# Routing logits with experts across tokens, reordered flag and weight steps, and ten extra turns before the first expert block

### Which function is being tuned?

```python
x_flat = layernorm(x).reshape(-1, 512)          # 2048 tokens
router_logits = x_flat @ gate_w.T               # 8 experts
top_w, sel = jax.lax.top_k(router_logits, 2)
top_w = softmax(top_w, axis=-1)
tw = zeros((2048, 8)).at[tok_ids, sel].add(top_w)
# every expert: h = silu(x @ gate_proj.T) * (x @ up_proj.T); out = h @ down_proj.T, weighted by tw
```

### What was edited?

The logits of batches 0 to 2 are made with the gate weights as the stationary side (128 x 8) and 512 tokens moving, into one bank as experts by tokens; ScalarE copies that to SBUF, and four turns bring it back to tokens by experts. Batch 3 keeps the old way. The four turns of the limits go ahead of batch 2's product; `limits` on VectorE goes ahead of batch 2's logits, and the row statistics of batch 3 behind its ranking. All counts follow batch 3's logits. The weights of all batches are scaled in one pass, which stands in front of `dve_tokens`; `dve_weights` stands behind it. ScalarE's order changes with it. In the expert layer ten turns of the identity, which nothing reads, are put between the turn of the first rows and the first product. The diff, without the constructor's two semaphores and one tile and the same reordering in the fallback:

```diff
+    def pe_logits_across(self, pe, c):
+        if c == 0:
+            pe.wait_ge(self.gw_ready, 1)
+        else:
+            pe.wait_ge(self.lgT_done, c)
+        pe.wait_ge(self.x_copied[c], TB)
+        for d in range(DC):
+            ins = pe.matmul(self.LG[0:E, :], self.gw_centred[:, d, :], self.x_t[c % 2][:, d, :], start=(d == 0),
+                            stop=(d == DC - 1))
+        ins.then_inc(self.lt_done, 1)
+
+    def act_logits(self, act, c):
+        act.wait_ge(self.lt_done, c + 1)
+        if c >= 1:
+            act.wait_ge(self.lg_done, c)
+        act.copy(self.lgT[:, :], self.LG[0:E, :]).then_inc(self.lgT_done, 1)
+
+    def pe_logits_back(self, pe, c):
+        if c >= 2:
+            pe.wait_ge(self.lg_made, c - 1)
+        pe.wait_ge(self.lgT_done, c + 1)
+        for i in range(TB):
+            ins = pe.transpose(self.LT[c % 2][:, E * i:E * i + E], self.lgT[:, P * i:P * i + P], self.ident[0:E, 0:E])
         ins.then_inc(self.lg_done, 1)
...
-    def dve_scale(self, chain, c):
+    def dve_scale(self, chain):
 
         dve, link = chain.eng, chain.link
-        s = slice(TB * c, TB * c + TB)
-        dve.wait_ge(self.exped, c + 1)
-        link(dve.tensor_tensor(self.ex[:, s, :], self.keep[:, s, :], self.ex[:, s, :], ALU.mult))
-        link(dve.tensor_reduce(self.den[:, s], self.ex[:, s, :], AX.X, ALU.add))
-        link(dve.reciprocal(self.den[:, s], self.den[:, s]))
-        dve.tensor_tensor(self.tw[:, s, :], self.ex[:, s, :], self.den[:, s].unsqueeze(2).broadcast_to([P, TB, E]),
-                          ALU.mult).then_inc(self.scaled, 1)
+        dve.wait_ge(self.exped, B)
+        link(dve.tensor_tensor(self.ex[:, :, :], self.keep[:, :, :], self.ex[:, :, :], ALU.mult))
+        link(dve.tensor_reduce(self.den[:, :], self.ex[:, :, :], AX.X, ALU.add))
+        link(dve.reciprocal(self.den[:, :], self.den[:, :]))
+        link(dve.tensor_tensor(self.tw[:, :, :], self.ex[:, :, :], self.den[:, :].unsqueeze(2).broadcast_to([P, T, E]),
+                               ALU.mult))
...
     def dve_places(self, chain):
...
-        for c in range(B - 1):
-            self.dve_scale(chain, c)
         dve.wait_ge(self.counted, 1)
...
                 turn_batch(0)
                 pe.wait_ge(y_made, T)
-                lo.pe_logits(pe, 0)
+                lo.pe_logits_across(pe, 0)
                 turn_batch(1)
-                lo.pe_logits(pe, 1)
+                lo.pe_logits_back(pe, 0)
+                lo.pe_logits_across(pe, 1)
                 turn_batch(2)
-                lo.pe_logits(pe, 2)
-                rank.pe_count(pe, 0)
+                lo.pe_logits_back(pe, 1)
                 pe.wait_ge(bounds_ready, 1)
                 for j in range(4):
                     ins = pe.transpose(BOUNDS[:, P * j:P * j + P], per_part[:, j:j + 1], ident[:, :])
                 ins.then_inc(bounds_turned, 1)
+                lo.pe_logits_across(pe, 2)
                 turn_batch(3)
+                lo.pe_logits_back(pe, 2)
                 lo.pe_logits(pe, 3)
+                rank.pe_count(pe, 0)
                 for c in range(1, B):
                     rank.pe_count(pe, c)
                 rank.pe_index(pe)
...
                 copy_batch(0)
                 act.wait_ge(wsum_made, 1)
+                lo.act_logits(act, 0)
                 copy_batch(1)
                 norm_batch(0)
+                lo.act_logits(act, 1)
+                copy_batch(2)
                 rank.act_exp(act, 0)
-                copy_batch(2)
+                lo.act_logits(act, 2)
+                copy_batch(3)
                 norm_batch(1)
                 rank.act_exp(act, 1)
-                copy_batch(3)
                 norm_batch(2)
                 norm_batch(3)
                 rank.act_exp(act, 2)
...
                 for c in range(B):
-                    if c >= 2:
+                    if c == B - 2:
                         stats(c)
-                    if c == B - 1:
                         limits()
                     lo.dve_logits(dve, c)
                     rank.dve_choose(chain, c)
+                stats(B - 1)
                 rank.dve_places(chain)
-                rank.dve_scale(chain, B - 1)
+                rank.dve_scale(chain)
+                rank.dve_tokens(chain)
                 rank.dve_weights(chain)
-                rank.dve_tokens(chain)
...
             turn_rows(0, 1)
+            for _ in range(10):
+                pe.transpose(HB[:, 0:P], ident[:, :], ident[:, :])
             pe.wait_ge(x_lo_done, 1)
             pe.wait_ge(gu_lo, 1)
             product(GATE, 0, slice(0, 1), 0).then_inc(gate_done, 1)
```

More of the change, by code:

```diff
@@ L181, with __init__ @@
     XN, BANKS = 8, 3
-    def __init__(self, sb, sem, outer, dram, x_t, turn_banks, GS, LT):
+    def __init__(self, sb, sem, outer, dram, x_t, turn_banks, GS, LT, LG=None):
         self.dram, self.rt, self.X, self.ident, self.negh = dram, outer["route"], outer["X"], outer["ident"], outer["negh"]
         self.x_t, self.turn_banks, self.GS, self.LT = x_t, turn_banks, GS[:, 0:E], LT
+        self.LG = LG
+        if LG is not None:
+            self.lgT = sb("lgT", [E, N])
+            self.lgT_done, self.lt_done = sem("lgT_done"), sem("lt_done")
         self.gw = sb("gw", [P, DC, E])
@@ L284, in pe_logits @@
         ins.then_inc(self.lg_done, 1)
+    def pe_logits_across(self, pe, c):
[19 more added lines that the diff above has]
+            ins = pe.transpose(self.LT[c % 2][:, E * i:E * i + E], self.lgT[:, P * i:P * i + P], self.ident[0:E, 0:E])
+        ins.then_inc(self.lg_done, 1)
     def dve_logits(self, dve, c):
@@ L345, in __init__ @@
         self.IDX, self.TAB, self.LAST = idx_bank[:, 0:2 * REAL], tab_bank[0:1, 0:P], tab_bank[0:1, P:2 * P]
-        self.const, self.index_made, self.scaled = sem_("const"), sem_("index_made"), sem_("scaled")
+        self.const, self.index_made = sem_("const"), sem_("index_made")
         self.shifted, self.exped, self.kept, self.summed = (sem_(n) for n in ("shifted", "exped", "kept", "summed"))
@@ L445, in dve_weights @@
         link(ins)
-        dve.wait_ge(self.scaled, B)
         for at in (self.low, self.high):
@@ L670, in gat_rows @@
         lo = Logits(sb, sem, outer, dram, [c_raw[:, :, :], w_raw[:, 1:, :]], HBANK[0:Logits.BANKS],
-                    FBANK[0], FBANK[1:3])
+                    FBANK[0], FBANK[1:3], FBANK[0])
         rank = Rank(sb, sem, outer, lo, HBANK[3], HBANK[0], HBANK[1], outer["route"]["got"],
```

### What did one profiled run look like?

The page is one execution under the profiler, slowest core; times in us unless marked ns, Lnnn a source line. Parts: engine busy times, 40 slices in busy tenths (PEclk is TensorE's granted clock), DMA queues, the critical chain, the costliest instruction groups (busy, mean ns, idle before and its releaser), DMA issues.

```text
span 1031.5 us, 15385 instructions
## 1 busy us (share of the span) xinstructions
PE 967.9 (94%) x4811; PEld 828.7 (80%) x4811; DVE 650.9 (63%) x1449; ACT 392.4 (38%) x698; POOL 332.3 (32%) x417
## 2 busy tenths in 40 slices
PE   4999829999999999979999999999999999999997
PEld 3889818999988888858788888888888888888885
DVE  7988653442342553574897886858858857565446
ACT  4875434453443543342333442432423314222121
POOL 0356024664456753733220310322212310101020
PEclk8997559999999999999999999999999999999999
DMA  8477319886678744376374516563353552645551
GB/s 338 170 145 172 123 53 345 283 295 230 210 281 288 268 152 124 114 250 217 126 234 184 163 59 227 204 215 123 85 191 142 185 168 77 189 141 171 193 151 54
DMA packets 67761, 189.26 MB, mean 183 GB/s; under 512 B 8016, under 2 KB 8144, under 8 KB 66448
## 3 DMA queue, kind: packets, MB, share of 16 engines
q0 software_dynamic: 38064, 117.20, 36.3%
q1 hardware_dynamic: 29600, 70.89, 19.3%
HBM read 140.09 MB, written 50.60 MB: 185 GB/s over the span
## 4 chain that ended last, share of the span: by engine, by line
PE 73%; DVE 6%; issue 2%; DMA 2%; POOL 1%; ACT 1%; DVEq 0%; ACTq 0%; POOLq 0%
PE ps L79 23%; PE ps L81 23%; PE ps L80 23%; PE ps L1738 1%; PE ps L2098 1%; PE ps L1766 1%; DMA moe_rows<-xn_scratch,moe_index 1%; DVE raw L2788 1%; DMA w_scratch<-pre 1%; POOL dn_w_lo L1687 1%; DVE raw L2804 1%; DVE gu_w_lo L1921 1%; DVE logits L2450 0%; DVE f_x_lo L2463 0%; POOL pre L1693 0%
## 5 line engine op out<-in xcount | busy, mean ns | idle before, releaser
L79 PE MATMUL ps<-f_x_lo,f_w 128*128 128x512 f32 (+1 forms) x524 | 202.4, 386 | 3.5 <-DVE raw L1543 1.7
L81 PE MATMUL ps<-f_x_hi,f_w 128*128 128x512 f32 (+1 forms) x524 | 201.7, 385 | 0.0
L80 PE MATMUL ps<-f_x_hi,f_w 128*128 128x512 f32 (+1 forms) x524 | 201.6, 385 | 0.0
L1537 ACT ACTIVATE moe_rows<-ps 128x512 f32<-128x512 f32 x64 | 38.1, 596 | 219.4 <-PE ps L81 219.3
L79 PEld LDWEIGHTS ps<-f_x_lo,f_w 128*128 128x128 f32 x524 | 98.5, 188 | 23.8 <-DVE f_x_lo L2463 2.4
L81 PEld LDWEIGHTS ps<-f_x_hi,f_w 128*128 128x128 f32 x524 | 98.5, 188 | 19.5
L80 PEld LDWEIGHTS ps<-f_x_hi,f_w 128*128 128x128 f32 x524 | 98.6, 188 | 19.2
L79 PE MATMUL ps<-gu_w_lo,m_xT_hi 128*128 (+1 forms) x312 | 105.9, 340 | 7.9 <-issue 5.3
L1543 DVE TENSOR_TENSOR raw<-moe_rows,ps 128x512 f32<-128x512 f32 x64 | 43.9, 685 | 108.9 <-PE ps L81 104.0
L79 PE MATMUL ps<-f_w,kv_c_hi 128*128 128x512 f32 x256 | 101.9, 398 | 2.3 <-DVE x L2823 2.3
L80 PE MATMUL ps<-gu_w_hi,m_xT_lo 128*128 (+1 forms) x312 | 102.1, 327 | 0.0
(11 more groups left out here) (379 smaller groups left out, 2030.7 us busy)
## 6 DMA issues: line engine op xcount, KB each, us to landing
f_w<-w_scratch POOLq DMA_DIRECT2D x48, 1024.0 KB, 6.2
f_w<-w_scratch POOLq DMA_DIRECT2D x48, 512.0 KB, 5.5
w_scratch<-pre POOLq DMA_DIRECT2D x24, 768.0 KB, 5.1
raw<-in_moe_gu SPq DMA_DIRECT2D x32, 352.0 KB, 4.4
y_scratch<-m_y SPq DMA_DIRECT2D x39, 256.0 KB, 3.0
pre_raw<-in_ffn SPq DMA_DIRECT2D x24, 384.0 KB, 6.2
raw<-in_moe_dn SPq DMA_DIRECT2D x24, 256.0 KB, 4.6
x<-in_x SPq DMA_DIRECT2D x4, 1024.0 KB, 11.7
```

Of the source, the lines that this page charges most:

```text
L79: eng.matmul(out, lhs_hi, rhs_lo, start=start, stop=False)
L80: eng.matmul(out, lhs_lo, rhs_hi, start=False, stop=False)
L81: return eng.matmul(out, lhs_hi, rhs_hi, start=False, stop=stop)
L1537: act.activation(sg[:, k % 2, :], self.gate_bank(n, r), ACT.Silu).then_inc(self.silu, 1)
```

### How long did it take before?

| What | Before |
|---|---|
| time, median of three runs | 1032.19 us |
| time of the profiled execution | 1033.53 us |
| its span | 1031.5 us |
| TensorE busy | 967.9 us, 94% of the span |
| VectorE busy | 650.9 us, 63% |
| ScalarE busy | 392.4 us, 38% |
| GpSimd busy | 332.3 us, 32% |
| share of TensorE in the chain that ended last | 73% |

### What happened to the run time?

New time over old: 0.9962, so close to no change.

The changed kernel takes 1031.74 us (median of 20 runs, 1028.33 to 1035.33); the kernel before, run beside it, 1036.11 us (median of 20, 1030.76 to 1042.45). The ratio is 0.9962, 95% interval 0.9945 to 0.9979: faster by 0.38%, some 4 us, where 1021 us and 11 us less had been forecast. The profiled execution took 1031.45 us, its span is 1029.4 us. Single executions of either kernel lie several us apart, and each trace is one of them: the traced execution of the kernel before took 1033.53 us, 2.6 us under its median of 20. So the traces show where time goes, stretch by stretch, and the medians what the change is worth.

The account below looks back on a forecast made before the run. The routing was taken as bound by TensorE at half clock, and the kernel behind the entry by TensorE; about 10 us up to the token list and about 1 us at the entry gave 1032.2 - 11 = 1021 us, between 1017 and 1030.

Parts of the forecast that it names:

- the 9.5 us for the routing: Routing: VectorE's first step behind the counts was to come at about 115.5 us instead of 125.0, 9.5 us earlier.
- the claim that nothing would be lost later: Behind the expert entry: TensorE bounds the kernel there, so the 11 us gained before should last to the end.
- The clock holds.: Routing: long streams with short gaps should hold TensorE's clock at full until batch 3, saving about 12 us on TensorE.
- The estimate of 4.0 us for the new product: Routing: a batch's logits as 8 instructions of 512 moving columns, put at 4.0 us at full clock, 7.3 at half.
- The 12 us that TensorE was to save on batches 1 to 3: Routing: logits and turns of batches 1 to 3 at full clock save about 12 us; VectorE takes part back.
- VectorE's first step behind the counts (the first step of the places) 9.5 us earlier: End of the routing's counts: this step at about 115.5 us instead of 125.0, with VectorE's rankings, statistics and limits nearly on end.
- The token list 0.8 us sooner.: Behind the places: with tokens ahead of weights, the list follows the index product at once, about 0.8 us sooner.
- About 1 us at the entry: Entry to the experts: ten turns in the wait for split weights bring the clock's rise about 2 us forward, worth about 1 us.
- Behind the entry TensorE bounds the kernel, so the gain lasts.: Experts and after: with TensorE as the bound, the 11 us should last, giving 1021 us.
- The other side, at 1035 us,: Routing some 5 us longer as 8 stationary columns lose the clock, less 2 us for tokens and entry; no separate chance given.

### Why was the prediction right about the clock and wrong in the time?

The main cause of the measured gain, some 4 us (0.38%, between 0.21 and 0.55%), is TensorE's clock in the routing. Logits with 512 moving columns kept it at the full level of 2.4 GHz. With the old products of 8 moving columns put back, and all else of the change kept, the clock fell in the first logits, stayed at half (1.2 GHz) for 71.7 us, and the kernel took 1038.47 us against 1038.66 before (ratio 0.9993, 0.9959 to 1.0028). The forecast of 11 us less failed on two steps: a mis-sized term, the 9.5 us for the routing, and the claim that nothing would be lost later. The time forecast of 1021 us was also some 4 us too low at its start, as it went down from a median of three runs, 1032.2 us, where 20 runs gave 1036.11.

- *The clock holds.* Right. A batch's logits took 3.59 us and its turns 1.99 us; before, the logits of batches 1 and 2 took 6.83 us and the turns up to 3.65 us. The estimate of 4.0 us for the new product was near. The forecast that TensorE does no less work, so that the gain must come from the clock, held too: at the full clock the old product took 3.71 us. The 12 us that TensorE was to save on batches 1 to 3 came to 10.2 us, less 1.2 us for three turns back to tokens by experts. The Trainium skill's page "TensorE: Matmul & The Clock Gate" (Part 1: The HAM clock gate) says that the lower clock is the default and that activity releases it. The changed kernel's trace fits that in so far as the clock rose only once TensorE streamed again in the experts, at 151.2 us, 3.6 us behind the first expert product.
- *VectorE's first step behind the counts (the first step of the places) 9.5 us earlier, at about 115.5 us.* Too much: it came at 120.03 us, 5.0 us earlier, with logits that had started 1.7 us later. Measured from the first logits the stretch went from 39.9 to 33.2 us, 6.7 us less, and in the five traces of kernels with this routing it was 31.6 to 37.7 us. The step that failed was to let VectorE end last. VectorE itself was forecast well: it was ready 30.7 us behind the first logits, at 117.5 us, where 30.4 us (115.5 less 85.1) had been forecast. Then it waited 2.54 us for the counts: TensorE's clock was back at half by 110.9 us, and all four counts, moved behind batch 3's logits, took 2.13 us each and ended with their total at 119.99 us. With the count of batch 0 moved into TensorE's wait for batch 3's rows, VectorE's wait was gone and the stretch was 30.3 us. That wait for the rows, 1.0 to 2.3 us in these traces, had not been forecast either: a faster TensorE arrives before the rows do. In one trace the clock fell behind such a wait of 2.25 us, ahead of batch 3's logits, which then took 7.00 instead of 4.04 us.
- *The token list 0.8 us sooner.* Right: 11.70 instead of 12.44 us from the places to the list.
- *About 1 us at the entry, from ten turns that nothing reads.* Right in size, but not steady: the second turn of rows followed the first product by 6.20 and 6.64 us in two traces without the unread turns and by 3.93 to 6.08 us in six with them.
- *Behind the entry TensorE bounds the kernel, so the gain lasts.* Wrong. The experts were 5.9 us ahead at the second turn of rows and 9.6 us ahead at block 34 of 39 (on that way the kernel before had met two stretches at half clock, of 3.4 us each, and the changed one none); 2.1 us were left at the end. The 7.5 us between went from block 36 on, where ScalarE stood still in front of the SiLU for 6.92 us while the product that it needed was ready; TensorE then idled 4.81 us and ran at half clock for 6.8 us. The stall was in the same place in a second trace of the same kernel (5.27 us), in one with a count moved and in one without the ten unread turns at the entry, so it is no accident of one execution. GpSimd issues eight gathers at that time. With ScalarE's program moved by 64 idle instructions, or with the gathers issued behind that SiLU, the SiLU no longer stalled and the experts took 279.7 or 279.6 us instead of 284.7; but TensorE still idled 2.3 or 1.9 us there, as VectorE now waited without a named cause. With the old products put back VectorE waited there too, and TensorE idled 4.0 us. The kernel before issued the same gathers without such a wait in its one trace; what spares it was not tried. How much of the median this stall costs is not shown: the two kernels without it took 1029.41 and 1031.40 us, the changed kernel 1031.74, and the kernel with a count moved, which has it, 1029.12.
- *What carries the stall is open.* The trace shows no row that ends it. In three traces it ended 0.2 us behind the last gather's issue, in the changed kernel's first trace 1.7 us behind it. The Trainium skill's page "Runtime: NRT & Kernel Launch" (Instruction fetch mechanics) says that each sequencer fetches its program ahead through a DMA queue of its own, and that a taken branch out of what was fetched makes it wait. A wait for instructions would fit the dependence on the place in the program, but the traces do not bear it out: they record packets of instructions, and from 405 us to the end of the stall at 409.85 us the first trace has none. That the change moved ScalarE's later program, by its three copies and some waits, into the gathers is likewise argued and not shown.
- *The other side, at 1035 us,* rested on a clock that would not hold with 8 stationary columns. In all six traces with that product it stayed at the full level through the three products, and each took 3.59 us.

### What carries over to other kernels?

Where a few output columns are wanted from a long contraction, try the few columns as the stationary side and stream the many: here the work on TensorE was the same at equal clock (3.59 against 3.71 us), and the clock stayed up for the turns between the products too. When a stage gets faster, list again what ends last in it with the clock of each part: here small products moved to the end ran at the half clock, and data that used to be early was waited for. And when a stage far behind a change gets slower, look for an engine that waits for nothing the trace can name. Move its program by some idle instructions, or the burst that runs beside it, before explaining the wait by the work, and then look whether the wait has gone or only moved to another engine. Take the base of a forecast from enough runs: three gave a median 4 us too low here.

### What did the hardware show that was not expected?

- An engine stalled for 5.3 to 6.9 us at one place of its program while another issued eight gathers in 9.8 us. With 64 instructions more in front, or the gathers a little later, that engine went on, and a third engine waited 3.1 to 3.4 us instead.
- Across executions the clock rises and falls at different times: with the unread turns it rose between 0.8 us ahead of the first expert product and 4.7 us behind it, and the entry differed by 2 us between these traces.
